# A state scan in two levels of eight, load slots in dead activations, and GLU weights loaded a stage earlier

### What is the reference?

```python
x_in = x @ in_W.T + in_b                       # x: one sequence of 8192 positions x 512 channels
u = swapaxes(x_in, 1, 2)
dtA = A * dt[:, None]                          # A, C complex, 32 states a channel, 512 channels
k = 2 * einsum('hn,hnl->hl', Ceff, exp(dtA[:, :, None] * arange(L))).real
y = irfft(rfft(u, 2L) * rfft(k, 2L))[..., :L]  # a causal convolution along the sequence
y = gelu(y + u * D_skip[:, None])
z = einsum('oh,bhl->bol', glu_W, y) + glu_b[None, :, None]
a, g = split(z, 2, axis=1)
out = swapaxes(a * sigmoid(g), 1, 2) @ out_W.T + out_b + x
# then layernorm and residual, and a feed-forward whose weights are mixed from 8 experts by a gate
```

### Which lines change?

The scan runs in two levels. First the powers of a batch's step, 1 to 8, are made by doubling (`fill_steps`). Then seven steps advance all eight segments of eight chunks at once, and seven more add to each segment its predecessor's last state times the eight powers. Each step is four operations as before, on 2 x 32 x 8 elements where there were 2 x 32.

The taps' ring goes from three pairs to two, and the tables' from five groups to four. Ten more slots, each for the taps and tables of a pair, lie in u where its groups have been used: five in batch 0's part, five in batch 1's. A pair takes the slot that comes free first; from pair 16 on only slots in u are taken, and the two old tap slots become slots of y, four in all.

The GLU, output and gate weights (4 MB) are loaded into batch 2's part of u in the last outputs phase, behind the loads of its pairs 4 to 9. The GLU stage splits the GLU weights first; a memset of own_x1 moves behind the first activations.

```diff
-        XR, IR, OR, TR, PAIR, YR, YS = 2, 8, 5, 3, 2, 2, 2
+        XR, IR, OR, TR, PAIR, YR, YS = 2, 8, 4, 2, 2, 2, 2
+        SPAN = 8
...
+        FLAT = u.rearrange("p k c -> p (k c)")
+        s.raw = FLAT[:, 2 * BG * Q * CH:3 * BG * Q * CH]
+        TAPS, TABLES = P * PAIR * Q, PAIR * 2 * P
+        DEEP = BG * Q * CH // (TAPS + TABLES)
+        PER_PAIR = PAIR * Q * CH
...
+            return -(-(deep_base(d) + TAPS + TABLES) // PER_PAIR) if d >= 0 else 0
...
+        for n in range(NBATCH * PAIRS):
+            free = [max([covered(i - TR)] + [m + 1 for m, of in enumerate(taken) if of == i]) for i in range(TR + 2 * DEEP)]
+            taken.append(min(range(0 if n < PAIRS else TR, TR + 2 * DEEP), key=lambda i: free[i]))
...
+            return k % YS if k < PAIRS // 2 else (k - PAIRS // 2) % (YS + TR)
...
-                    if n >= TR:
-                        sp.wait_ge(out_used, (n - TR + 1) * PAIR)
+                    if pairs_until_free(n):
+                        sp.wait_ge(out_used, pairs_until_free(n) * PAIR)
...
+                def load_next_weights(i):
+
+                    if i == 0:
+                        sp.wait_ge(out_used, 3 * PAIRS * PAIR)
...
+                        if b_out == NBATCH - 1 and 5 <= i < 5 + KD + 2:
+                            load_next_weights(i - 5)
...
+                def fill_steps(b):
+
+                    n = SCAN_OPS * b
+                    nc.vector.tensor_copy(steps[:, 0, :, 0], scan_same[:, b * BG:(b + 1) * BG]).then_inc(scan_op, 1)
+                    nc.vector.tensor_copy(steps[:, 1:3, :, 0], scan_cross[:, ::-1, b * BG:(b + 1) * BG]).then_inc(scan_op, 1)
...
+                    for k in (1, 2, 4):
...
+                def advance(Z, to, which, n):
+
+                    a, more = multiplied(Z, steps[:, 0, :, which], steps[:, 1:3, :, which][:, ::-1], to)
+                    dve.wait_ge(scan_op, n + 1)
+                    nc.vector.tensor_tensor(to, to, a, ALU.add).then_inc(scan_op, 1)
+
+                    dve.wait_ge(scan_op, n + 3)
+                    nc.vector.tensor_tensor(to, to, more, ALU.add).then_inc(scan_op, 1)
...
+                for b in range(NBATCH):
+                    n = fill_steps(b)
                     S = states[:, b % XR]
...
+                    dve.wait_ge(x_kept, PAIRS * (b + 1))
+                    for r in range(SPAN - 1):
+                        n = advance(S[:, :, :, r:CH:SPAN], S[:, :, :, r + 1:CH:SPAN], slice(0, 1), n)
+                    for at in range(SPAN, CH, SPAN):
+                        n = advance(S[:, :, :, at - 1:at], S[:, :, :, at:at + SPAN], slice(0, SPAN), n)
```

In the GLU stage:

```diff
+                for k in range(KD):
+                    nc.scalar.activation(gw_hi[:, k], glu_stage[:, k], ACT.Copy).then_inc(w_hi, 1)
                 for b in BLOCKS:
...
                     if b < 0:
-                        for k in range(KD):
-                            act.wait_ge(glu_w_loaded[k], 16)
-                            nc.scalar.activation(gw_hi[:, k], glu_stage[:, k], ACT.Copy).then_inc(w_hi, 1)
```

More of the change, by code:

```diff
@@ L669, in project_and_powers, with convolve @@
         nc.all_engine_barrier()
-def convolve(nc, s, u, scan_same, scan_cross, tap_weights, skip):
+def convolve(nc, s, u, scan_same, scan_cross, tap_weights, skip, glu_WT, out_WT, gate_w1T):
     with ExitStack() as ctx:
         sb, ps, sem = tensors(nc, s, ctx)
-        XR, IR, OR, TR, PAIR, YR, YS = 2, 8, 5, 3, 2, 2, 2
+        XR, IR, OR, TR, PAIR, YR, YS = 2, 8, 4, 2, 2, 2, 2
+        SPAN = 8
         PAIRS = BG // PAIR
@@ L691, in convolve, with deep_base, covered, slot_of @@
         first_taps = sb("first_taps", [P, QUADS, P])
+        FLAT = u.rearrange("p k c -> p (k c)")
[3 more added lines that the diff above has]
+        PER_PAIR = PAIR * Q * CH
+        def deep_base(d):
+            return d // DEEP * BG * Q * CH + d % DEEP * (TAPS + TABLES)
+        deep_taps = [FLAT[:, deep_base(d):deep_base(d) + TAPS].rearrange("p (j c) -> p j c", j=P) for d in range(2 * DEEP)]
+        deep_tables = [FLAT[:, deep_base(d) + TAPS:deep_base(d) + TAPS + TABLES].rearrange("p (g m j) -> p g m j", g=PAIR, m=2)
+                       for d in range(2 * DEEP)]
+        def covered(d):
+            return -(-(deep_base(d) + TAPS + TABLES) // PER_PAIR) if d >= 0 else 0
+        taken = []
+        for n in range(NBATCH * PAIRS):
+            free = [max([covered(i - TR)] + [m + 1 for m, of in enumerate(taken) if of == i]) for i in range(TR + 2 * DEEP)]
+            taken.append(min(range(0 if n < PAIRS else TR, TR + 2 * DEEP), key=lambda i: free[i]))
+        def slot_of(n):
+            return taken[n]
+        def y_slot_of(k):
+            return k % YS if k < PAIRS // 2 else (k - PAIRS // 2) % (YS + TR)
+        def uses_before(n, of):
+            return sum(of(m) == of(n) for m in range(n))
+        def pairs_until_free(n):
+            last = [m for m in range(n) if slot_of(m) == slot_of(n)]
+            return max(covered(slot_of(n) - TR), last[-1] + 1 if last else 0)
         zeros = y_s[0:G // PAIR, 0].rearrange("p j i t -> p (j i t)")
@@ L695, in convolve @@
         AT = PAIR * 2 * CH
-        scan_a, scan_b = sb("scan_a", [P, 2, BG]), sb("scan_b", [P, 2, BG])
+        scan_a, scan_b = sb("scan_a", [P, 2, BG, SPAN]), sb("scan_b", [P, 2, BG, SPAN])
+        steps = sb("steps", [P, 3, BG, SPAN])
         vp = ps("vp", [P, PAIR, 2, P])
@@ L702, in convolve @@
         pg_in_loaded = [sem(f"pg_in_loaded{i}") for i in range(IR // PAIR)]
-        pg_out_loaded = [sem(f"pg_out_loaded{i}") for i in range(OR)]
-        taps_loaded = [sem(f"taps_loaded{i}") for i in range(TR)]
+        taps_loaded = [sem(f"taps_loaded{i}") for i in range(TR + 2 * DEEP)]
+        tables_loaded = [sem(f"tables_loaded{i}") for i in range(TR + 2 * DEEP)]
         taps_cleared, cleared = sem("taps_cleared"), sem("cleared")
@@ L711, in convolve @@
         scan_op = sem("scan_op")
+        next_weights_loaded = sem("next_weights_loaded")
         out_used, y_kept = sem("out_used"), sem("y_kept")
-        y_saved = [sem(f"y_saved{i}") for i in range(YS)]
+        y_saved = [sem(f"y_saved{i}") for i in range(YS + TR)]
+        y_slots = [y_s[:, i] for i in range(YS)] + [
+            taps[:, i].rearrange("p j c -> p (j c)").rearrange("p (k i t) -> p k i t", k=2 * PAIR, i=2) for i in range(TR)]
+        taps_slots = [taps[:, i] for i in range(TR)] + deep_taps
+        tables_slots = [pg_out[:, i * PAIR:(i + 1) * PAIR] for i in range(TR)] + deep_tables
         PHASES = [(0, None), (1, None), (2, 0), (3, 1), (None, 2), (None, 3)]
-        SCAN_OPS = 4
+        SCAN_OPS = 2 + 4 * 3 + 4 * (SPAN - 1) + 4 * (CH // SPAN - 1)
         IN_PAIRS = NBATCH * PAIRS
@@ L742, in load_taps, with load_tables @@
                         sp.wait_ge(zeros_saved, 16 * COPIES)
-                    if n >= TR:
-                        sp.wait_ge(out_used, (n - TR + 1) * PAIR)
+                    if pairs_until_free(n):
+                        sp.wait_ge(out_used, pairs_until_free(n) * PAIR)
                     of, rows = s.kernel[0, n], P // COPIES
-                    sp.dma_start(taps[:, n % TR].rearrange("p j c -> p (j c)"),
+                    sp.dma_start(taps_slots[slot_of(n)].rearrange("p j c -> p (j c)"),
                                  bass.AP(of.tensor, of.offset, [[PER_COPY + rows * PAIR * Q, COPIES], [PAIR * Q, rows],
[L749 to L755, removed]
+                                                                [1, P * PAIR * Q]])).then_inc(taps_loaded[slot_of(n)], 16)
+                def load_tables(n):
+                    sp.dma_start(tables_slots[slot_of(n)], s.powers[n * PAIR:(n + 1) * PAIR].rearrange("g p m j -> p g m j")
+                                 ).then_inc(tables_loaded[slot_of(n)], 16)
+                def load_next_weights(i):
+                    if i == 0:
+                        sp.wait_ge(out_used, 3 * PAIRS * PAIR)
+                    if i < KD:
+                        to, of = s.raw[:, i * 2 * D:(i + 1) * 2 * D], glu_WT[i * P:(i + 1) * P, :]
+                    else:
+                        at = (2 * KD + (KD, 0)[i - KD]) * D
+                        to = s.raw[:, at:at + KD * D].rearrange("p (k n) -> p k n", k=KD)
+                        of = (out_WT, gate_w1T)[i - KD].rearrange("(k p) n -> p k n", p=P)
+                    sp.dma_start(to, of).then_inc(next_weights_loaded, 16)
                 for b_in, b_out in PHASES:
                     for i in range(PAIRS):
+                        if b_out == NBATCH - 1 and 5 <= i < 5 + KD + 2:
+                            load_next_weights(i - 5)
                         if b_out is not None:
@@ L761, in _ @@
                             load_taps(n)
-                            for g in range(n * PAIR, (n + 1) * PAIR):
-                                load_out(g)
+                            load_tables(n)
                         if b_in is not None:
                             load_in(b_in * PAIRS + i)
```

(108 more changed lines are left out.)

### What did one profiled run look like?

How to read it: one execution, slowest core, us unless ns; L and a number is a source line. 1 busy time by engine, 2 the same in 40 slices (tenths; PEclk the granted TensorE clock), 3 DMA queues, 4 the chain that set the end, 5 groups by cost and what they waited for, 6 DMA issues and landing times. The chain is left out here.

```text
span 1944.0 us, 30967 instructions; the slowest of 8 cores (1918.7 to 1944.0 us)
## 1 busy us (share of the span) xinstructions
PE 1572.5 (81%) x11205; PEld 1198.9 (62%) x11205; DVE 1313.9 (68%) x3265; ACT 694.5 (36%) x1348; POOL 519.9 (27%) x649
## 2 busy tenths in 40 slices
PE   3998666565888877677999999999999994387787
PEld 2776555353555544356777777777777773265665
DVE  4888999089647370047677666776777663999994
ACT  5997554341222201152333333333333321123212
POOL 1324445200000000004344434444444441122213
PEclk9999888796888888888999999999999997598989
DMA  3223444664878777688444444444444402799991
GB/s 88 73 75 98 126 129 109 163 159 104 218 205 216 200 210 213 197 221 210 130 130 130 130 130 130 130 131 135 137 138 132 125 13 67 240 308 305 309 325 54
DMA packets 193520, 308.39 MB, mean 159 GB/s; under 512 B 22032, under 2 KB 102672, under 8 KB 193368
## 3 DMA queue, kind: packets, MB, share of 16 engines
q1 hardware_dynamic: 139168, 266.64, 46.4%
q10 hardware_dynamic: 53240, 35.59, 6.5%
q0 software_dynamic: 960, 4.18, 0.8%
HBM read 268.36 MB, written 106.94 MB: 193 GB/s over the span
## 5 line engine op out<-in xcount | busy, mean ns | idle before, releaser
L1416 POOL TENSOR_TENSOR rstdc<-varc,minus_half 128x1 f32<-128x1 f32 x192 | 153.1, 798 | 875.5 <-DVE varc L1280 875.5
L71 PE MATMUL zp<-g_hi,gw_hi 128*128 128x512 f32 x512 | 208.0, 406 | 25.0 <-DVE gw_lo L1379 21.3
L71 PE MATMUL zp<-g_hi,gw_lo 128*128 128x512 f32 x512 | 203.9, 398 | 0.0
L71 PE MATMUL zp<-g_lo,gw_hi 128*128 128x512 f32 x512 | 203.7, 398 | 0.0
L841 PE MATMUL yp<-taps,u 128*64 128x128 f32 x1024 | 146.1, 418 | 36.9 <-DMA taps<-kernel_d 36.8
L1760 DVE SCALAR_TENSOR_TENSOR mixed<-expert,gate,mixed 128x1024 f32<-128x1024 f32 x112 | 165.1, 1474 | 7.5 <-DMA expert<-tw_d 0.5
L984 DVE TENSOR_TENSOR scan_a<-scan_same,states 128x64 f32<-128x64 f32 x248 | 67.0, 270 | 141.6 <-ACT states L898 133.2
L1225 ACT ACTIVATE hp<-hp,gate_bias 128x512 f32<-128x512 f32 x64 | 42.4, 662 | 254.5 <-PE hp L71 254.5
L71 PEld LDWEIGHTS zp<-g_hi,gw_hi 128*128 128x128 f32 x512 | 97.7, 191 | 46.8 <-DVE gw_lo L1379 21.6
L841 PEld LDWEIGHTS yp<-taps,u 128*64 128x64 f32 x1024 | 75.7, 163 | 73.4 <-issue 36.4
L852 PE MATMUL yp<-pg_out,states 32*64 32x128 f32 x2048 | 100.2, 318 | 23.2 <-DVE states L991 22.9
(11 more groups left out here) (265 smaller groups left out, 3946.5 us busy)
## 6 DMA issues: line engine op xcount, KB each, us to landing
expert<-tw_d SPq DMA_DIRECT2D x128, 512.0 KB, 6.0
taps<-kernel_d SPq DMA_DIRECT2D x64, 512.0 KB
tw_d<-in_TW1T SPq DMA_DIRECT2D x64, 512.0 KB, 6.0
tw_d<-in_TW2T SPq DMA_DIRECT2D x64, 512.0 KB, 7.3
pg_in<-powers_d SPq DMA_DIRECT2D x64, 256.0 KB, 5.5
pg_out<-powers_d SPq DMA_DIRECT2D x128, 128.0 KB, 9.6
y_d<-y_s ACTq DMA_DIRECT2D x32, 512.0 KB, 15.4
y_t<-y_d SPq DMA_DIRECT2D x64, 256.0 KB, 7.4
```

The lines of the kernel that those rows point to most:

```text
L71: done = nc.tensor.matmul(out_, a, b, start=(first and k == 0 and m == 0), stop=(last and k == pairs - 1 and m == 2))
L1416: nc.gpsimd.tensor_tensor(rstdc[:, which, i], varc[:, which, i], s.minus_half[:, :], ALU.pow).then_inc(root[which], 1)
```

### How long did it take before?

| what | before |
|---|---|
| time, median of 3 runs | 1943.56 us |
| the profiled execution: its own time, its span | 1945.87 us, 1944.0 us |
| spans of the eight cores | 1918.7 to 1944.0 us |
| busy: TensorE, VectorE, ScalarE, GpSimd | 1572.5, 1313.9, 694.5, 519.9 us |
| outputs of batch 0 begin, outputs of batch 3 end | 432.33, 815.3 us |
| the barrier's end (first instruction of GLU), first GLU matmul | 820.34, 836.70 us |

### What happened to the run time?

The edit saved 0.52% of the run time.

The changed kernel takes 1931.01 us (median of 6 runs) where the kernel before takes 1940.47 us (median of 6, the three above and three more): a ratio of 0.9948, 95% interval [0.9929, 0.9967]. It is 0.5% faster, not 3.4% as forecast. Ratios and intervals leave out slow runs, in which the cores of a die show a lower granted clock and take longer.

What follows compares the result with a forecast made beforehand. The prediction took TensorE to be held by waits for the scan, for taps and pg_in, and for GLU weights, with neither TensorE nor DMA full. Savings of 20 + 44 - 5 + 8 = 67 us gave 1877 us, range 1850 to 1915.

Steps and rivals of the forecast that it cites:

- slots to load ahead: Outputs phases: deep slots in dead u let loads run ahead at 255 GB/s, saving some 44 us.
- The weights: Outputs phases: the 4 MB of GLU weights counted among 81 MB that take about 318 us, where 77 MB took some 362.
- the first wait: Outputs of batch 0: TensorE waits 22.9 us for the scan; the shorter scan takes about 20 us off.
- the 21.3 us that GLU's first matmul waited: GLU's beginning: wait for weights loaded and split only after the barrier; earlier loads and split save about 8 us.
- just moves up: GLU after its first matmul: bound by TensorE, so it only starts earlier; no saving of its own counted.
- The 5 us that a ring of two slots was to cost at the beginning: Beginning: a ring of two costs perhaps 5 us until the first slots in u come free.
- The counter-case: Outputs: transfers already at their rate, deep slots bring nothing, weights add 19 us; about 1940 us; within 2% had chance 0.16.

### Why was the prediction wrong?

The kernel was forecast to take 1877 us and took 1931 us, 0.5% less than before. The main cause: the outputs of the convolution were bound by the bytes of their transfers (14.2 MB less made them 77 us shorter), so that slots to load ahead gave them next to nothing, and the 4 MB of weights put into them made them 17.4 us longer. What the total gained, 9.5 us, is no more than the 12 us that the GLU stage gained by chance from where its tiles came to lie.

- **The step that failed: that slots to load ahead would lift the transfers from about 220 GB/s, at a busy share of the DMA engines of 0.76 to 0.80, to 255 GB/s, worth 44 us.** They did not. With up to ten slots more, the queue of loads waited 76 us for slots where it had waited 253, and the rate rose from 207 to 217 GB/s on core 3; the outputs took 364.3 us for 350.4. With a ring of three slots put back and the rest of the change kept they took 368.5 us and the kernel 1934.55 us, though the queue waited 249 us for slots again. With half of most taps loads left out (14 MB less) they took 287.4 us and the kernel 1852.58 us, with as many packets, so bytes are what they wait for. The engines did have room: in 10 us of the changed kernel with saves of y beside the loads they moved 252 GB/s. But in the 10 us before, with loads always ready and few saves beside them, they moved 185, and more slots do not change that. What holds them there stays open: all loads go through one queue, and all eight cores load at once, and no run changed either. Nor is a share near 0.6 the most that one queue takes: with half the taps left out, the loads' queue took 91% of the engines in one stretch of 5 us.
- **The weights were counted as part of a stage that would still get shorter.** With their loads put back behind the barrier, the outputs took 346.9 us, 17.4 less, and the gap before GLU 23.8 us, 5.7 more. Moved into a stage bound by transfers, the 4 MB cost three times what they saved.
- **The scan was to take 20 us off the first wait; it took 12.3.** The mechanism held, the size was off: each of the 14 steps, of four operations, was taken at 2.9 us, from operations of 778 ns. The seven steps that read and write every eighth chunk take 1.1 us an operation and about 4.3 us a step, the others 0.69 us and about 2.65. The Trainium skill, SBUF — State Buffer, "Door 1: The DMA port swizzle (why `[64,N]` ≈ `[32,N]`)", says that SBUF has 16-byte cachelines and that each access that crosses to a new line pays a penalty. A stride of eight fp32 elements is 32 bytes, and the trace agrees, 1.10 us for 0.69, though no run changed the stride alone.
- **Of the 21.3 us that GLU's first matmul waited, 8 were to be saved; 5.4 were, in the median core.** The weights' split, 3.9 us on ScalarE, now stands ahead of Gelu, and the first matmul waits until the low parts of all four tiles of the block's activations are made.
- **That the GLU "just moves up" was wrong.** It is bound by TensorE, as was forecast, but its matmuls became cheaper: 389 ns for 395, 701.5 us for 713.5 from the first to the last gate matmul. The kernel before with only the new order of the tiles took 1923.58 us and 700.0 us there; with only 128 unused bytes a partition put ahead of the activations, 1933.52 us and 700.2 us. The forecast did not count the tiles' place at all, so this gain is luck.
- **The 5 us that a ring of two slots was to cost at the beginning** were not tried by themselves.
- **The counter-case, that the transfers were already at their rate and slots bring nothing, was the right mechanism.** Its reason, that all eight cores load alike, no run tried. It forecast 4 us saved and 1940 us; the scan, the outputs and the gap together saved 12.3 - 13.9 + 5.4 = 3.8 us. That the sums meet is partly luck, as the outputs were to lose 24 us, the scan to save 20 and the gap 8. Its time missed the result by the GLU's 12 us, less what the other stages gave back.

### What carries over to other kernels?

A DMA share below 1 is not room that more slots open: see what rate the loads reach in a stretch in which they already stand ready (here 174 to 200 GB/s with few saves beside them, 219 to 260 with many), and test with slots taken away and with bytes left out. A load moved out of a wait into a stage bound by transfers is paid for there; what it saves must be more than its bytes at that stage's rate. When a change shifts tiles in SBUF, compare the mean duration of matmuls that it did not touch before the time is put down to the change.

### What did the runs show of the hardware?

- An fp32r matmul of 128x512 with 128x128 weights took 389 ns where both operands began at the same offset modulo 256 bytes (both 160, or both 32) and 395 ns where one began at 160 and one at 32. In the trace such matmuls overlap, and over the GLU's some 3000 of them the difference came to 12 us. Other offsets, and so whether 256 bytes is the period, and why it is so, were not tried.
- TensorE's granted clock rose with bytes left out. From 600 to 650 us on core 3 it was 0.90 of 2.4 GHz in the changed kernel, a mean between the levels of 1.2 and 2.4 GHz, with TensorE busy 42.39 of 50 us; with half of most taps loads left out it was 1.00 (2.4 GHz), with TensorE busy all 50 us.
- Loads from one queue, one always issued behind the other, moved 1.65 MB in 10 us on a core, in 56% of its DMA engines' time, and 1.59 MB in the next 10 us, in which ScalarE's saves brought the core from 185 to 252 GB/s.
- A VectorE operation on 512 fp32 elements took 0.69 us on eight neighbours at a time and 1.10 us on every eighth.
